# An eight-core interaction tower: GpSimd's share of units 2 to 13, the second tile's gathers and split, and two blocks of the first h

## The chip, the cores and the metric

The kernel runs on the eight cores of one Trainium2 chip, each with 256 of the 2048 rows of the batch and no exchange between cores. The time is the device time of the slowest core in microseconds. A core has TensorE (PE in the profile; PEld is its weight load), VectorE (DVE), ScalarE (ACT), GpSimd (POOL) and SyncE (SP, which here only issues DMAs). They run their own instruction lists in order and meet through semaphores.

## What is computed

39 tables of embeddings with 16 values each are looked up by id, giving x0 of [rows, 39, 16]. Two layers of pairwise products follow, then three dense layers. Cut to what matters:

```python
z0 = einsum('bid,bjd->bdij', x0, x0).reshape(B, D, 39 * 39)
cur0 = relu(einsum('bdk,kl->bld', z0, W0))             # 128 rows: next_h (64), direct0 (64)
next_h, direct0 = split(cur0, 2, axis=1)
z1 = einsum('bid,bjd->bdij', x0, next_h).reshape(B, D, 39 * 64)
cur1 = relu(einsum('bdk,kl->bld', z1, W1))             # 128 rows
z = sum(concatenate([direct0, cur1], axis=1), axis=-1) # over the 16 values
h = relu(concatenate([z, dense_ctx], axis=1) @ W_top1 + b_top1)
y = relu(h @ W_top2 + b_top2) @ W_top3
```

## The kernel before

A core's rows are two tiles of 128. A tile is cut into four chunks of 4 embedding dimensions by 128 rows, 512 columns, so there are eight chunks (0 to 3 of the first tile, 4 to 7 of the second). For a chunk the products of layer 0 are two *units* of kind `B` (three and four blocks of up to 117 rows by 512 columns), those of layer 1 are five units of kind `O` (four blocks of 128 by 512 each). `UNITS` lists all 56 in the order in which every engine takes them: chunk 0's B units (0, 1), then for each chunk c the two B units of c + 1 and the five O units of c. So units 2, 3 are chunk 1's B, 4 to 8 chunk 0's O, 9, 10 chunk 2's B, 11 to 15 chunk 1's O, 16, 17 chunk 3's B, 18 to 22 chunk 2's O, 23, 24 chunk 4's B, and so on to 55. `SLOT[c]` is the first unit behind the O units of chunk c - 1: 2, 9, 16, ...

For a unit, PE spreads rows of x over the partitions by a matmul into one of four PSUM banks (L836). DVE multiplies the bank with `aa` (B: shifted copies of x) or `vv` (O: copies of h) into `zz`, a ring of five (L642), and PE contracts each block with its weights into `cur` (L865). A letter per block says how:

- `f`: PE contracts `zz` in fp32 as it is, two instructions a block.
- `p`: ACT rounds the block to `ph` (L480), POOL subtracts to get the remainder `pl` (L386), PE contracts high with high, high with low and low with high: three fast passes.
- `d`: the same three passes, but DVE multiplies in the PSUM bank (L650), ACT rounds it to `dh` (L487), DVE subtracts to `dl` (L656). The bank comes free for the spread of unit u + 4 only after `dl` of unit u.

`contract` takes a unit's blocks in the order f, d, p. `SLOT_WAYS` holds the letters for the B units of a chunk and the O units of the chunk before it.

Around the units: h of chunk c is made by ACT (`make_h`, L470) from the last B unit of c, and SP lays it out in `vv` by four DMAs of 256 KB that repeat each row eight times (`lay_h`, L347). `aa` of a chunk comes from PE (`copy_x` L811, ACT `take_x` L445, `copy_a` L818, ACT `take_a` L455) and three DMAs (`lay_aa`, L354). POOL gathers embedding rows by indirect DMA, one per table (L376): 15 for the first tile, the other 24 tables of which are looked up by matmul, and 39 for the second tile, dealt out among units 2 to 13 ahead of `rests(u)` by `GATHER_COUNTS`. The embeddings are split into three bf16 parts before they are transposed: high part by ACT (L434), rest by DVE or POOL (L599, L391), middle by ACT (L441), third by DVE or POOL (L604, L396). The second tile's split (`ALL`) is 640 columns wide; DVE does its rest and third part behind units 16 and 18, and PE's transposes for chunk 4 (`copy_x(4)`, at unit 16) wait for it. POOL adds the two halves of w0 (L411) after the first tile's split; DVE makes the low parts of w0 and w1 (L737, L740).

Ring and order limits that matter: product u waits until unit u - 5 is contracted; remainders `ph`/`pl` have a ring of four; POOL has one list, in which gathers, splits and remainders follow each other.

Of the kernel before, what the change touches and what calls it, by code (L numbers as in the profile page):

```python
# [31 lines left out]
Q = D // DQ  # L32
# [19 lines left out]
    + [(["pff", "pfff"], ["ffff", "pfff", "ffff", "pfff", "ffff"])]  # L52
    + [(["pfd", "pfff"], ["ppfd", "ppfd", "ppfd", "pppd", "pppd"])]
# [5 lines left out]
AHEAD = 4  # L59
ZRING, PRING, DRING = 5, 4, 4  # L60
# [3 lines left out]
def units():  # L64
# [5 lines left out]
    for c in range(CHUNKS):  # L70
# [17 lines left out]
           for ways, _ in SLOT_WAYS[:CHUNKS])  # L88
# [18 lines left out]
W0_AT, W1_AT = FIRST_B[1], FIRST_O[0]  # L107
# [8 lines left out]
GATHER_COUNTS = {2: 8, 3: 3, 5: 7, 7: 5, 9: 5, 10: 2, 11: 3, 12: 3, 13: 3}  # L116
GATHERS_AT = {u: (sum(GATHER_COUNTS[w] for w in GATHER_COUNTS if w < u), sum(GATHER_COUNTS[w] for w in GATHER_COUNTS if w <= u))
              for u in GATHER_COUNTS}
assert sum(GATHER_COUNTS.values()) == F

# [55 lines left out]
def build(nc, ids, ids_small, tables, small, sel_x, sel_hi, lo_steps, w0a, w0b, w1, dense_t, wts, wt3, b1, b2, out):  # L176
# [3 lines left out]
    with ctx:  # L180
# [107 lines left out]
        MLPS, AA, HL = 5, 16 * (V0 - 1), 16 * V1  # L288
# [5 lines left out]
        SELI = SELO + T1 * 128  # L294

# [3 lines left out]
        SPLITS_DVE = [(2, "rest"), (3, "rest"), (ALL, "rest"), (ALL, "third")]  # L299
        SPLITS_POOL = [(0, "rest"), (1, "rest"), (0, "third"), (1, "third"), (2, "third"), (3, "third")]  # L300
# [20 lines left out]
        with nc.Block() as block:  # L321

            @block.sync
            def _(sp):
# [48 lines left out]
            def _(pool):  # L373
# [36 lines left out]
                pool.wait_ge(w0_in, 32)  # L410
                nc.gpsimd.tensor_tensor(w0[0:ROWS0, :, :], w0[0:ROWS0, :, :], w0t[0:ROWS0, :, :], ALU.add).then_inc(w0_added, 1)  # L411
                for u in range(U):
                    for f in range(*GATHERS_AT.get(u, (0, 0))):
                        gather(1, f)
                    rests(u)

            @block.scalar
            def _(act):
# [17 lines left out]
                def split_middle(k):  # L436
                    if k < 2:
# [667 lines left out]
```

## Time and profile before

| | |
|---|---|
| three runs | 257.03, 257.17, 258.27 us, median 257.17 |
| profiled execution | 257.65 us; its slowest core spans 255.8 us, the others 250.0 to 255.5 |
| busy, slowest core | PE 221.7 us (87%), DVE 205.2 (80%), POOL 201.6 (79%), ACT 113.4 (44%) |
| POOL | 141.6 us remainders in 51, 54.7 us gathers in 54 |
| DVE | 75.0 + 29.0 us products in 56, 20.7 + 24.4 us for `d` blocks |

The profile is that of the slowest core in one execution. Times are from the start of its span. The granted clock of PE is given in parts of 2.4 GHz: 0.50 is 1.2 GHz. In a timeline row the first number is the start, the second the length, and the bracket at the end tells how long the engine had been idle and what released it; `x4` are four instructions of one kind merged.

### The profile page before, as it was taken

Reading aid. Unit: us, or ns where it says so; the run is one execution under the profiler, and the core shown is the slowest. Engines: PE = TensorE matmul, PEld = TensorE weight load, DVE = VectorE, ACT = ScalarE, POOL = GpSimd, SP = SyncE. Lnnn points to the kernel's source line nnn. Section 1 sums busy time; section 2 is a strip of 40 time slices with the busy share of each in tenths; the row PEclk is TensorE's granted clock in tenths of the full one; section 3 lists DMA queues with packets and bytes.
Section 4 is the critical chain, followed back from the end, with each engine's and each line's share of the span. In section 5 each row is a group of like instructions: output and inputs, shape, how many; then the busy total and the mean of one; then the engine's idle time right before and its main releaser. Section 6 shows DMA issues by size and latency. Waiting matters only on the chain.

```text
span 255.8 us, 2470 instructions; the slowest of 8 cores (250.0 to 255.8 us)
## 1 busy us (share of the span) xinstructions
PE 221.7 (87%) x832; PEld 141.7 (55%) x843; DVE 205.2 (80%) x192; ACT 113.4 (44%) x147; POOL 201.6 (79%) x116
## 2 busy tenths in 40 slices
PE   4985899449999967729999899987999999998995
PEld 1683344124445544414776577565657777786674
DVE  5359399398787735999979987999999889999812
ACT  2711482012234702056715863672478457636502
POOL 4735978977888889579787999794999969949920
PEclk9998899956999979986999999999999999999999
DMA  5992002705860480000280074038004800800000
GB/s 94 260 324 50 3 8 31 145 5 135 170 152 9 116 157 13 0 0 0 89 177 13 0 176 103 1 102 165 10 0 126 151 3 7 151 9 0 0 0 1
DMA packets 11496, 18.90 MB, mean 74 GB/s; under 512 B 2712, under 2 KB 4642, under 8 KB 11228
## 3 DMA queue, kind: packets, MB, share of 16 engines
q1 hardware_dynamic: 9756, 18.30, 31.1%
q0 software_dynamic: 1728, 0.45, 2.2%
q8 instruction: 6, 0.10, 0.2%
q14 instruction: 6, 0.05, 0.1%
HBM read 6.04 MB, written 0.00 MB: 24 GB/s over the span
## 4 chain that ended last, share of the span: by engine, by line
POOL 26%; DVE 25%; PE 21%; issue 14%; SPq 5%; DMA 5%; ACT 2%; DVEq 0%; ACTq 0%; POOLq 0%
POOL emb L376 16%; DVE zz L642 14%; PE cur L865 13%; POOL pl L386 9%; DVE spread L650 4%; PE spread L795 3%; DMA vv<-s0h 3%; SPq L347 3%; SPq L354 3%; DMA aa<-aa 2%; DVE dl L656 1%; DVE feat L689 1%; DVE half L686 1%; PE spread L918 1%; POOL w L411 1%
## 5 line engine op out<-in xcount | busy, mean ns | idle before, releaser
L386 POOL TENSOR_TENSOR pl<-zz,ph 128x1536 fp32r<-128x1536 f32 (+4 forms) x51 | 141.6, 2805 | 20.5 <-ACT ph L480 20.3
L480 ACT ACTIVATE ph<-zz 128x1536 fp32r<-128x1536 f32 (+4 forms) x51 | 61.8, 1211 | 87.2 <-DVE zz L642 72.8
L642 DVE TENSOR_TENSOR zz<-spread,vv 128x1536 f32<-128x1536 f32 (+1 forms) x40 | 75.0, 1880 | 10.5 <-DMA vv<-s0h 7.7
L376 POOL DMA_INDIRECT emb<-in_tbl,ids_s x54 | 54.7, 1013 | 22.3 <-issue 13.7
L865 PE MATMUL cur<-ph,w1h 128*128 128x512 f32 x102 | 44.2, 433 | 6.3 <-POOL pl L386 6.3
L865 PE MATMUL cur<-pl,w1h 128*128 128x512 f32 x102 | 40.4, 396 | 0.0
L865 PE MATMUL cur<-ph,w1l 128*128 128x512 f32 x102 | 40.3, 395 | 0.0
L642 DVE TENSOR_TENSOR zz<-spread,aa 117x1536 f32<-117x1536 f32 (+2 forms) x16 | 29.0, 1818 | 7.5 <-DMA aa<-aa 3.1
L865 PE MATMUL cur<-zz,w 117*128 117x512 f32 x64 | 32.3, 631 | 0.2 <-DVE zz L642 0.2
L865 PE MATMUL cur<-zz,w1s 128*128 128x512 f32 x56 | 28.7, 636 | 0.1
L865 PEld LDWEIGHTS cur<-ph,w1h 128*128 128x128 f32 x102 | 19.3, 189 | 15.2 <-POOL pl L386 9.9
L656 DVE TENSOR_TENSOR dl<-spread,dh 128x512 fp32r<-128x512 f32 (+1 forms) x36 | 24.4, 679 | 0.6 <-issue 0.6
L865 PEld LDWEIGHTS cur<-ph,w1l 128*128 128x128 f32 x102 | 19.4, 190 | 5.5 <-issue 1.7
L487 ACT ACTIVATE dh<-spread 128x512 fp32r<-128x512 f32 (+1 forms) x36 | 21.2, 588 | 2.1 <-DVE spread L650 1.1
L865 PEld LDWEIGHTS cur<-pl,w1h 128*128 128x128 f32 x102 | 19.4, 190 | 4.5
L650 DVE TENSOR_TENSOR spread<-spread,vv 128x512 f32<-128x512 f32 x30 | 20.7, 689 | 0.2
L865 PE MATMUL cur<-dh,w1h 128*128 128x512 f32 x30 | 17.8, 595 | 2.3 <-DVE sum L665 1.3
L836 PE MATMUL spread<-xs,selx 128*128 128x512 bf16 (+1 forms) x46 | 18.1, 401 | 1.9 <-DVE dl L656 1.5
L865 PEld LDWEIGHTS cur<-zz,w 117*128 117x128 f32 x64 | 12.4, 205 | 9.6 <-issue 8.7
L865 PEld LDWEIGHTS cur<-zz,w1s 128*128 128x128 f32 x56 | 11.8, 211 | 9.6 <-issue 8.3
L599 DVE TENSOR_TENSOR rest<-emb,parts 128x160 f32<-128x160 f32 (+1 forms) x3 | 9.1, 3026 | 6.8 <-ACT parts L434 6.8
L836 PEld LDWEIGHTS spread<-xs,selx 128*128 128x128 bf16 (+1 forms) x56 | 6.1, 109 | 14.3 <-issue 8.4
(109 smaller groups left out, 259.7 us busy)
## 6 DMA issues: line engine op xcount, KB each, us to landing
vv<-s0h SPq DMA_DIRECT2D x32, 256.0 KB
aa<-aa SPq DMA_DIRECT2D x18, 234.0 KB
w1s<-in_w SPq DMA_DIRECT2D x1, 1280.0 KB
wt<-in_wts SPq DMA_DIRECT2D x1, 1024.0 KB
vv<-in_small SPq DMA_DIRECT2D x4, 240.0 KB
emb<-in_tbl,ids_s POOLq DMA_INDIRECT x54
aa<-in_small SPq DMA_DIRECT2D x2, 240.0 KB
w<-in_w0a SPq DMA_DIRECT2D x1, 448.0 KB
```

Source lines behind the costliest of these rows:

```text
L347: sp.dma_start(vv[:, c % 2, v, :], rows).then_inc(h_laid, 16)
L354: sp.dma_start(aa[0:ROWS0, v, :], aa[at:at + ROWS0, V0 - 1, :]).then_inc(aa_laid, 16)
L376: nc.gpsimd.indirect_dma_start(emb[:, t, f, :], None, tables[f], bass.IndirectOffsetOnAxis(ap=ids_s[:, t, f:f + 1], axis=0),).then_inc(row ...
L386: nc.gpsimd.tensor_tensor(pl[0:rows, p, 0:n, :], zz[0:rows, u % ZRING, 0:n, :], ph[0:rows, p, 0:n, :].bitcast(f32), ALU.subtract).then_inc ...
L480: nc.scalar.activation(ph[0:rows, p, 0:n, :], zz[0:rows, u % ZRING, 0:n, :], ACT.Copy).then_inc(high_p, 1)
L487: nc.scalar.activation(dh[0:rows, d % DRING, :], spread[u % AHEAD][0:rows, :], ACT.Copy).then_inc(high_d, 1)
L599: nc.vector.tensor_tensor(rest_of(k), emb_of(k), part(0, k), ALU.subtract).then_inc(low_split, 1)
L642: nc.vector.tensor_tensor(zz[0:rows, u % ZRING, 0:n, :], one, other, ALU.mult).then_inc(zz_made, 1)
L650: nc.vector.tensor_tensor(bank, bank, other_of(u, whole(u)), ALU.mult).then_inc(d_made, 1)
L656: nc.vector.tensor_tensor(dl[0:rows, d % DRING, :], spread[u % AHEAD][0:rows, :], dh[0:rows, d % DRING, :].bitcast(f32), ALU.subtract).the ...
L836: nc.tensor.matmul(spread[u % AHEAD][0:rows, :], selx[:, at:at + rows], xs[:, c % Q, :], start=True, stop=True).then_inc(spreads_made, 1)
L865: last = nc.tensor.matmul(acc[:, :], w[0:rows, :], x[0:rows, :], start=first and n == 0, stop=final and n == len(terms) - 1)
```

## The change

- `SLOT_WAYS`: units 2 to 13 have no `p` block any more. Units 2, 3 are all `f`; units 4 to 8 are `fffd`; 9 and 10 are `ffd`, `fffd`; 11 to 13 `fffd`, 14 `ppfd`, 15 `pppd` as before. In all 67 `f`, 107 `p`, 42 `d` instead of 60, 120, 36, and 42 remainders on POOL instead of 51.
- Gathers of the second tile: all ahead of the first remainder in POOL's list, in portions that wait for finished units (`GATES`).
- The second tile's rest and third part move from DVE to POOL, behind remainders 14 and 15; ACT's middle part one unit earlier.
- The sum of w0's halves moves from POOL to DVE, ahead of its splits of the first tile; the low part of w0 from before unit 2's product to before unit 5's.
- h of chunk 0: blocks 0 and 1 are spread by an fp32 matmul with a selection each and copied by ACT, SP lays only blocks 2 and 3. The transposes for chunk 2 move behind this, from unit 2 to unit 4, and `copy_a(2)` behind unit 4's contraction.

```diff
 SLOT_WAYS = (
     [(["fff", "ffff"], None)]
-    + [(["pff", "pfff"], ["ffff", "pfff", "ffff", "pfff", "ffff"])]
-    + [(["pfd", "pfff"], ["ppfd", "ppfd", "ppfd", "pppd", "pppd"])]
+    + [(["fff", "ffff"], ["fffd"] * T1)]
+    + [(["ffd", "fffd"], ["fffd", "fffd", "fffd", "ppfd", "pppd"])]
...
+BY_PE = 2
...
-W0_AT, W1_AT = FIRST_B[1], FIRST_O[0]
+W0_AT, W1_AT = FIRST_O[0] + 1, FIRST_O[0]
...
-GATHER_COUNTS = {2: 8, 3: 3, 5: 7, 7: 5, 9: 5, 10: 2, 11: 3, 12: 3, 13: 3}
...
+GATES = [(0, 9), (2, 5), (4, 3), (5, 3), (6, 3), (7, 2), (8, 3), (9, 3), (10, 2), (11, 3), (12, 3)]
...
+        laid_to = lambda c: 16 * (V1 * (c + 1) - BY_PE)
...
                def lay_h(c):
-                    for v in range(V1):
+                    for v in range(0 if c else BY_PE, V1):
...
                split_last(3)
-                pool.wait_ge(w0_in, 32)
-                nc.gpsimd.tensor_tensor(w0[0:ROWS0, :, :], w0[0:ROWS0, :, :], w0t[0:ROWS0, :, :], ALU.add).then_inc(w0_added, 1)
+                at = 0
+                for units_done, n in GATES:
+                    if units_done:
+
+                        pool.wait_ge(groups_done, units_done)
+                    for f in range(at, at + n):
+                        gather(1, f)
+                    at += n
                 for u in range(U):
-                    for f in range(*GATHERS_AT.get(u, (0, 0))):
-                        gather(1, f)
                     rests(u)
+                    if u == SLOT[Q - 3] + SPLIT_AT + 3:
+                        split_rest(ALL)
+                    if u == SLOT[Q - 3] + SPLIT_AT + 4:
+                        split_last(ALL)
...
+                def take_h(v):
+                    act.wait_ge(h_spreads_made, v + 1)
+                    nc.scalar.activation(vv[:, 0, v, :], h_bank(v)[:, :], ACT.Copy).then_inc(h_spreads_taken, 1)
...
                     if u == B0:
                         make_h(0)
+                        for v in range(BY_PE):
+                            take_h(v)
...
-                        if u == SLOT[c] + AHEAD - 1:
+                        if u == SLOT[c] + (AHEAD - 1 if c else 2):
                             take_x(c + 2)
-                        if u == SLOT[c] + AHEAD:
+                        if u == SLOT[c] + (AHEAD if c else 3):
                             take_a(c + 2)
...
-                    if u == SLOT[Q - 3] + SPLIT_AT + 2 + AHEAD:
+                    if u == SLOT[Q - 3] + SPLIT_AT + 1 + AHEAD:
                         split_middle(ALL)
...
                    else:
-                        dve.wait_ge(h_laid, HL * (c + 1))
+                        dve.wait_ge(h_laid, laid_to(c))
+                        if c == 0:
+                            dve.wait_ge(h_spreads_taken, BY_PE)
...
                 for q in range(BANKFULS):
                     pick(q)
+                dve.wait_ge(w0_in, 32)
+                nc.vector.tensor_tensor(w0[0:ROWS0, :, :], w0[0:ROWS0, :, :], w0t[0:ROWS0, :, :], ALU.add).then_inc(w0_added, 1)
                 split_rest(2)
...
-                    if u == SLOT[Q - 3] + SPLIT_AT + 1 + AHEAD:
-                        split_rest(ALL)
-                    if u == SLOT[Q - 3] + SPLIT_AT + 3 + AHEAD:
-                        split_last(ALL)
...
+                def spread_h(v):
+
+                    at = SELH + 2 * 128 * v
+                    nc.tensor.matmul(h_bank(v)[:, :], selx[H:L, at:at + 2 * 128].bitcast(f32), hh,
+                                     start=True, stop=True).then_inc(h_spreads_made, 1)
...
-                        if u == SLOT[c]:
+                        if u == SLOT[c] and c:
                             copy_x(c + 2)
-                        if u == SLOT[c] + 2:
+                        if u == SLOT[0] + 1 and c == 0:
+
+                            pe.wait_ge(h_made, 1)
+                            pe.wait_ge(copies_taken, 4)
+                            for v in range(BY_PE):
+                                spread_h(v)
+                        if u == SLOT[0] + 2 and c == 0:
+
+                            pe.wait_ge(h_spreads_taken, BY_PE)
+                            copy_x(2)
+                        if u == SLOT[c] + 2 and c:
                             copy_a(c + 2)
...
                     contract(u)
+                    if u == SLOT[0] + 2:
+                        copy_a(2)
```

## Rows read from the trace of the kernel before

**Rows 1.** The page, chain of waits that ended last, by engine.
```profile
POOL 26%; DVE 25%; PE 21%; issue 14%; SPq 5%; DMA 5%; ACT 2%; DVEq 0%; ACTq 0%; POOLq 0%
```

**Rows 2.** Stretches: length, busy PE, PEld, DVE, ACT, POOL; clock, DMA share, GB/s.
```profile
51.50:61.30 9.80, 6.50 (x10) 3.02 (x11) 9.80 (x6) 3.05 (x5) 7.80 (x8) 0.50 0.15 32
92.20:95.30 3.10, 3.10 (x8) 2.32 (x8) 1.19 (x2) 0.00 (x0) 2.49 (x3) 0.50 0.85 180
...
131.20:242.20 111.00, 105.77 (x446) 74.83 (x452) 106.22 (x101) 64.02 (x77) 97.31 (x33) 1.00 0.30 64
```

**Rows 3.** Timeline, 95 to 114 us, POOL, DVE and PE: start, length, what.
```profile
95.56 10.49 POOL L386 TENSOR_TENSOR pl<-zz,ph 128x1024 fp32r<-128x1024 f32 x4
...
98.89 8.22 DVE L599 TENSOR_TENSOR rest<-emb,parts 128x640 f32<-128x640 f32 x1 [5.50 <-ACT parts L434]
...
111.62 1.90 DVE L604 TENSOR_TENSOR parts<-rest,parts 128x640 bf16<-128x640 f32 x1
...
113.57 0.61 PE L811 MATMUL copied_x<-selx,parts 128*128 128x128 bf16 x4 [6.12 <-DVE parts L604]
```

**Rows 4.** Timeline of PE, pitch of fp32 passes and of fast passes.
```profile
67.05 0.19 PEld L865 LDWEIGHTS cur<-zz,w1s 128*128 128x128 f32 x1 [0.24 <-issue]
67.48 0.19 PEld L865 LDWEIGHTS cur<-zz,w1s 128*128 128x128 f32 x1 [0.24 <-issue]
...
86.58 0.39 PE L865 MATMUL cur<-pl,w1h 128*128 128x512 f32 x1
...
87.27 0.39 PE L865 MATMUL cur<-pl,w1h 128*128 128x512 f32 x1
```

**Rows 5.** Groups by shape: busy us, mean ns of one; idle before, releasers.
```profile
L386 POOL TENSOR_TENSOR pl<-zz,ph 128x1536 fp32r<-128x1536 f32 x30 | 105.1, 3537 | 14.7 <-ACT ph L480 14.7
L376 POOL DMA_INDIRECT emb<-in_tbl,ids_s x54 | 54.7, 1013 | 22.3 <-issue 13.7 <-DVE emb L593 5.8 <-DMA ids_s<-in_ids 2.6
...
L650 DVE TENSOR_TENSOR spread<-spread,vv 128x512 f32<-128x512 f32 x30 | 20.7, 689 | 0.2
L656 DVE TENSOR_TENSOR dl<-spread,dh 128x512 fp32r<-128x512 f32 x30 | 20.4, 679 | 0.6 <-issue 0.6
...
L411 POOL TENSOR_TENSOR w<-w,zz 117x896 f32<-117x896 f32 x1 | 2.1, 2078 | 0.0
```

**Rows 6.** Timeline of the head and of chunk 0, 27 to 52 us.
```profile
27.95 0.43 DVE L599 TENSOR_TENSOR rest<-emb,parts 128x160 f32<-128x160 f32 x1 [1.10 <-ACT parts L434]
...
38.33 1.08 DVE L737 TENSOR_TENSOR w0l<-w,w0h 117x896 fp32r<-117x896 f32 x1
...
41.26 0.59 ACT L470 ACTIVATE s0h<-cur 64x512 f32<-64x512 f32 x1 [2.99 <-PE cur L865]
...
44.06 2.81 DVE L740 TENSOR_TENSOR w1l<-w1s,w1h 128x2560 fp32r<-128x2560 f32 x1
...
48.01 0.94 POOL L376 DMA_INDIRECT emb<-in_tbl,ids_s  x1 [0.30 <-issue]
...
51.22 8.89 DVE L642 TENSOR_TENSOR zz<-spread,vv 128x2048 f32<-128x2048 f32 x4 [4.35 <-DMA vv<-s0h]
...
51.55 0.80 PE L865 MATMUL cur<-ph,w0h 117*128 117x512 f32 x1 [3.69 <-POOL pl L386]
```

**Rows 7.** The stretch in which h of chunk 0 is laid; columns as in rows 2.
```profile
41.90:47.10 5.20, 5.20 (x18) 2.49 (x17) 4.97 (x3) 1.24 (x2) 5.02 (x3) 1.00 0.70 105
```

**Rows 8.** Timeline, from aa of chunk 2 to products 9 and 11.
```profile
57.77 0.60 ACT L455 ACTIVATE aa<-copied_a 126x512 f32<-126x512 f32 x1 [0.78 <-issue]
...
64.34 1.23 DVE L642 TENSOR_TENSOR zz<-spread,aa 117x1024 f32<-117x1024 f32 x1 [1.45 <-DMA aa<-aa]
...
71.30 1.76 DVE L642 TENSOR_TENSOR zz<-spread,vv 128x1536 f32<-128x1536 f32 x1 [1.59 <-DMA vv<-s0h]
```

**Rows 9.** Timeline, product and remainder of unit 23.
```profile
131.18 1.76 DVE L642 TENSOR_TENSOR zz<-spread,aa 117x1536 f32<-117x1536 f32 x1 [1.61 <-DMA aa<-aa]
...
134.12 2.41 POOL L386 TENSOR_TENSOR pl<-zz,ph 117x1024 fp32r<-117x1024 f32 x1 [1.19 <-ACT ph L480]
```

More of the change, by code:

```diff
@@ L113 @@
 GATHER_PICKS = {LOOKED + 7: 1, LOOKED + 9: 2, LOOKED + 10: 3, LOOKED + 11: 4, LOOKED + 12: 5, LOOKED + 13: 6, LOOKED + 14: 7}
[L116 to L119 removed]
+GATES = [(0, 9), (2, 5), (4, 3), (5, 3), (6, 3), (7, 2), (8, 3), (9, 3), (10, 2), (11, 3), (12, 3)]
+assert sum(n for _, n in GATES) == F
 BLOCKS = [-(-VOCAB[f] // LO) for f in ORDER[:LOOKED]]
@@ L278, in build @@
         aa_laid, h_laid = sem("aa_laid"), sem("h_laid")
+        h_spreads_made, h_spreads_taken = sem("h_spreads_made"), sem("h_spreads_taken")
         shift_made, shift_by_dve, shift_by_act = sem("shift_made"), sem("shift_by_dve"), sem("shift_by_act")
@@ L294, in build @@
         SELI = SELO + T1 * 128
+        SELH = SELI + 128
         SPLITS_ACT = [(0, "first"), (1, "first"), (0, "second"), (2, "first"), (1, "second"), (3, "first"),
                       (2, "second"), (3, "second"), (ALL, "first"), (ALL, "second")]
-        SPLITS_DVE = [(2, "rest"), (3, "rest"), (ALL, "rest"), (ALL, "third")]
-        SPLITS_POOL = [(0, "rest"), (1, "rest"), (0, "third"), (1, "third"), (2, "third"), (3, "third")]
+        SPLITS_DVE = [(2, "rest"), (3, "rest")]
+        SPLITS_POOL = [(0, "rest"), (1, "rest"), (0, "third"), (1, "third"), (2, "third"), (3, "third"), (ALL, "rest"), (ALL, "third")]
         split_by_act = lambda k, what: SPLITS_ACT.index((k, what)) + 1
@@ L599, in split_rest @@
                     nc.vector.tensor_tensor(rest_of(k), emb_of(k), part(0, k), ALU.subtract).then_inc(low_split, 1)
-                def split_last(k):
-                    dve.wait_ge(high_split, split_by_act(k, "second"))
-                    nc.vector.tensor_tensor(part(2, k), rest_of(k), part(1, k), ALU.subtract).then_inc(low_split, 1)
                 def take_shifts(c):
@@ L799, in copy_x @@
                 def copy_x(c):
-                    if c // Q:
-                        pe.wait_ge(low_split, split_by_dve(ALL, "third"))
-                    else:
-                        pe.wait_ge(low_split_pool, split_by_pool(3, "third"))
+                    pe.wait_ge(low_split_pool, split_by_pool(ALL if c // Q else 3, "third"))
                     if c:
@@ L1037, in _selections @@
         at += 128
-    x[:, at:] = np.eye(128)
+    x[:, at:at + 128] = np.eye(128)
+    at += 128
+    for v in range(BY_PE):
+        for m in range(128):
+            x[H + J1 * v + m // A1, at + 2 * (128 * v + m) + 1] = 1
     return x
```

11 lines of the change are left out of this document (7 added, 4 removed).

## The prediction

> **What bounds the kernel now.** I read the chain of waits first, then the stretches, then the timeline of one stretch. The chain names GpSimd first, 26% of the span, ahead of DVE and PE [rows 1]. The stretches say where. From 131.2 to 242.2 us DVE is busy for 106.2 of 111.0 us, PE for 105.8 and POOL for 97.3 [rows 2]: three engines nearly full, DVE fullest, and this part of the program isn't edited. Before it stand unit 0 (33 us) to unit 22, and the waste is there. In 51.5 to 61.3 us PE is busy 6.5 of 9.8 us at a granted clock of 0.50, which is 1.2 GHz, and 92.2 to 95.3 us are at 1.2 GHz too [rows 2]. Around 100 us DVE holds a single instruction, the split of the second tile's remainder: it starts at 98.89 us and lasts 8.22 us, behind four GpSimd subtractions in a row that end at 106.05 us; PE then sits idle for 6.12 us before the transposes at 113.57 us, released by the third part [rows 3]. The queue behind it all is POOL's: 54 gathers at 1.01 us and their gaps [rows 5], with the remainders `pl` of units 2 to 16 in between.
>
> **Units of account.** An `f` block costs PE two passes at a pitch of 0.43 us, so 0.86 us; a `p` or `d` block costs three at 0.23 (0.69 us from the first of them to the next block's), so 0.685 [rows 4]. A spread is one such pass, 0.22. On DVE a product of three whole blocks is 1.75 us, and a `d` block adds a product of 0.69 and a rest of 0.68 [rows 5], 0.60 each by the distance of their starts, so a unit with a `d` takes 2.95 us. POOL's remainder of three blocks is 3.54 us [rows 5], an undisturbed gather 0.94 plus a gap of 0.30 [rows 6].
>
> **Removed, units 2 to 15.** 13 `p` blocks in nine instructions leave POOL: 13 by 1.18 (a third of 3.54) is 15.3 us, and a little more because most of the nine are short. The w0 sum leaves it too, 2.08 us [rows 5]. PE gets 7 more `f`, 13 fewer `p` and 6 more `d`: 6.0 less 8.9 plus 4.1, +1.2 us. DVE gets six blocks as `d` in place of whole ones: 6 by (1.20 less 0.53), +4.0 us, and loses 10.1 us of splitting [rows 3].
>
> **Head.** The w0 sum on DVE should cost what the low part of w0 does, 1.08 us [rows 6]. It stands ahead of the split of groups 2 and 3, where DVE idles for 1.10 us [rows 6], so it is free if it runs at once. It reads two SBUF tensors while POOL splits groups 0 and 1, and the 8.22 us of [rows 3] show what such a pair does. I bound it at 0 to 1.5 us and take 1.0, nearer to the blocked row. POOL's own 2.08 us ended before the first product and freed no one else. So all of chunk 0 moves 1.0 us later.
> The Trainium skill ("SBUF — State Buffer", section "SBUF: two separate sides") has the port pair locked for one whole instruction, the loser blocked: by that the sum loses one POOL step at most, half a microsecond. The trace disagrees in part, since 8.22 us spans three boundaries between POOL instructions.
>
> **Chunk 0's h.** It was ready at 41.85 us and its four copies let DVE start at 51.22 [rows 6]; in 41.9 to 47.1 us the queues moved 5.2 by 105 GB/s, 0.55 MB of the 1.0 [rows 7]. Two copies are 0.5 MB and land some 5.4 us after h: 42.85 plus 5.4 is 48.3 us. The other two blocks are two fp32 matmuls (1.72 us) behind unit 2 and two copies of 0.6 on ACT: PE ends unit 2 at 45.5, the spreads at 47.5, ACT at 48.3. DVE, with the low part of w1 (2.81 us) behind it, is free at 47.9. Three ends within half a microsecond: unit 4's product at 48.4 instead of 51.22. Bounds: 47.9 if both are early, 50.5 if the DMAs land with their old tail.
> The wait that this adds on PE (h spread, then `h_spreads_taken` ahead of the transposes of chunk 2) has nothing late behind it: PE does unit 3 (four `f`, to 50.9) in between.
>
> **A new wait.** Units 4 to 8 now carry a `d`. PE lays spread 8 into unit 4's bank only after unit 4's low part, and DVE makes that after the low part of w0 (1.08) and product 5: 48.4 + 1.75 + 0.6 + 1.08 + 1.75 + 0.6 is 54.2. PE stands from 50.9 to 54.2, 3.3 us. Before it stood 3.69 us there and then ran at 1.2 GHz to 61.3 [rows 2, 6]; another idle of 2.6 us was followed by 3.1 us of it [rows 2]. Half clock for 3 to 7 us costs half of that; I take 2.4 (bounds 0 and 5).
>
> **Units 4 to 15 on PE.** Unit 4 starts at 54.3 and ends at 60.2, four units of 3.5 (three `f`, one `d`, a spread) to 74.4, unit 9 to 77.4 with the transposes, unit 10 to 80.9, 11 to 84.8, 12 to 88.3, 13 to 91.8. DVE stays ahead at 2.95 a unit, with waits of 1 to 2 us for `aa` and `vv`: ACT's `aa` of chunk 2 ends at 61.0 instead of 58.37, product 9 followed it by 6.0 us and product 11 by 12.9 [rows 8], giving 67 and 73.9. ACT does block in `take_a(2)` until unit 4 ends, with `dh` of unit 6 queued behind it and DVE's rest and product behind that; DVE is 4 us ahead there, so it costs nothing.
> The gathers: 39 by 1.24 is 48.5 us from 31 us, but each portion waits for a unit. From unit 4 on portions (3.7 us) and units (3.5) keep step, and the last begins when unit 11 ends: 84.8 plus 3.7 is 88.5, against 95.5 before.
>
> **Second tile.** Rows land 2 us later, ACT's high part ends at 91.8, POOL's rest takes 640/1536 of 3.54 plus overhead, 1.7 us (bounds 1.5 and 2.3), to 93.5; remainder 15 to 97.0; third part to 98.7. PE is at unit 15's `p` blocks at 95.8, waits 1.2, ends at 99.1 and transposes at once, where it stood until 113.57 before. No 6 us of idle, no 1.2 GHz after it.
> The Trainium skill ("GPSIMD Engine Reference", section 4.1 Engine selection) puts two-input elementwise work at about twice the time on GpSimd and so on VectorE, which speaks against this edit; here DVE took 8.22 and 1.90 us for it, so the measurement decides.
>
> **From unit 16.** POOL runs without a gap: 16 to 100, 17 to 102.4, 18 from 102.4, then 3.5 each, unit 22 to 119.9, unit 23 from 119.9 instead of 134.12, 14.2 us earlier [rows 9]. DVE: product 18 at 96.5 (h of chunk 2 laid), then at the ring's pace; ACT takes `aa` of chunk 4 at 106.6, DVE's fold of tile 0 ends by 115, product 23 at 115 instead of 131.18, 16.2 earlier [rows 9]. After that everything shifts as one. DVE's lead over POOL grows by 2 us and can hide a part of POOL's waits; PE, 95% busy there, follows POOL. I carry 15.3, between 14.2 and 16.2. Span 255.8 less 15.3 is 240.5. The profiled execution took 257.65, 1.85 more than its span: 242.35, and against the median 257.17 of the three runs 241.9. **Forecast 242.0.**
>
> **Rivals.**
> 1. *Only the stalls go, not the queue.* Half clock lasts the full 10 us as in [rows 2] (2.5 more), the DMAs keep their tail (2 more), and the rest and third part on POOL wait on the port as DVE did (up to 3 each). That gives back 3 to 9 us: 245 to 251. For it: DVE's products 16 and 18 wait for data in my walk as well. Against: each needs its own bad luck.
> 2. *More than forecast.* No drop of the clock after 50.9 (2.4), the w0 sum free (1.0), DVE's three folds falling in POOL's gaps (its feature fold of tile 0 waited there too): 236 to 239.
> 3. *Slower: the fp32 units at 1.2 GHz.* With no short work in units 4 to 12 and gates tied to them, a clock that doesn't recover makes each unit 7.0 and holds back gathers, split and chunk 4. Nine units by 3.5 is 31 us, less the 2.4 counted: 270. It decides from about 35 us at half clock. Against: the clock was full from 131.2 to 242.2 us with PE busy 95%, and PE is as busy in these units; it came back after 3.1 and 10 us [rows 2].
> 4. *POOL was no bound.* If only the 6.12 us before the transposes go, with a little clock: 250. The row of 8.22 us on DVE speaks for it, the gap of 9.4 us behind h against it.
>
> **Chances.** Forecast (239 to 245) 0.58; first rival with the fourth (245 to 251) 0.24; second 0.12; third 0.04; nothing measurable 0.02. Range 236 to 250: it takes in the second rival, the forecast and most of the first. A measurement of this kernel tells about 0.5% from no change. Faster by more 0.93, within 0.03, slower 0.04.
>
> **What would show it.** Unit 4's product at 48 to 49 us; PE's idle near 51 of about 3 us and what clock follows; the last gather near 88; no POOL wait of PE before unit 14; transposes of chunk 4 near 99; product 23 near 115; from there to the end the same 124.6 us as before. Wrong if PE runs at 1.2 GHz past 65 us, if DVE's w0 sum lasts over 2 us, if POOL's split takes over 2.5, or if the late part stretches because the three engines meet in another phase.

## The result: 1% faster, not 6%

| | median | runs | against before, with its 95% interval |
|---|---|---|---|
| before | 257.62 us | 257.03 to 258.27 | |
| after | 255.3 us | 254.23 to 264.6 | 0.9895 [0.9847, 0.9944] |

In some executions one die of the chip is granted a lower clock and ends later: 264.6 us is such a one, the ratios compare executions without it, and e2, e4 and e7 below had too few of these for a ratio.

The forecast was 242.0 us in a range of 236 to 250, so the time lies 5 us above the range. The profiled execution of the changed kernel took 255.5 us. First the page of its slowest core, busy times and then the chain of waits that ended last:

```profile
PE 224.1 (88%) x840; PEld 141.3 (56%) x840; DVE 205.2 (81%) x203; ACT 110.4 (43%) x146; POOL 184.9 (73%) x108
...
PE 37%; DVE 32%; issue 11%; POOL 7%; DMA 3%; ACT 3%; another core or an unknown queue 3%; SPq 2%; DVEq 0%; POOLq 0%; ACTq 0%
```

POOL's share of the chain has fallen from 26% [rows 1] to 7%, and its busy time from 201.6 to 184.9 us: the queue that I had named as the bound is one no longer. PE and DVE took its place. The same execution, core by core (span from the first to the last instruction, mean granted clock):

```profile
core 0: 253.9 us, clock 0.960
core 1: 249.5 us, clock 0.973
core 2: 246.4 us, clock 0.972
core 3: 250.2 us, clock 0.980
core 4: 248.2 us, clock 0.979
core 5: 240.3 us, clock 0.993
core 6: 248.5 us, clock 0.973
core 7: 241.5 us, clock 0.986
die 0 (median of its cores): 249.9 us, clock 0.972
die 1 (median of its cores): 244.9 us, clock 0.982
```

Before, the cores lay within 5.8 us of each other (250.0 to 255.8) with die medians of 255.1 and 251.5. Now they spread over 13.6 us. The median core gained 5 to 7 us, core 5 gained 10.9 and stands at the forecast span of 240.5, and the slowest gained 1.9. The metric reads only the last one. So there are two questions: what the walk (my forecast's path through the program, unit by unit) missed on every core, and what makes one core so much later than another. From the timeline of each core of this execution I read where products 4, 18 and 23 start, the last gather, and the fold of tile 0 ahead of product 23 (its additions `half` and `feat`):

| core | product 4 | last gather | product 18 | fold | product 23 | span |
|---|---|---|---|---|---|---|
| my walk | 48.4 | 88.5 | 96.5 | ends by 115 | 115 | 240.5 |
| 0 | 49.64 | 95.31 | 99.94 | 8.06 + 0.28 | 129.40 | 253.9 |
| 1 | 51.08 | 92.12 | 100.12 | 1.17 + 3.48 | 123.33 | 249.5 |
| 2 | 50.28 | 94.22 | 99.06 | 0.45 + 3.47 | 120.61 | 246.4 |
| 3 | 51.92 | 94.41 | 98.99 | 1.08 + 3.49 | 124.70 | 250.2 |
| 4 | 46.17 | 88.86 | 95.23 | 10.80 + 0.28 | 122.92 | 248.2 |
| 5 | 46.23 | 86.96 | 93.22 | 0.47 + 3.47 | 114.02 | 240.3 |
| 6 | 46.21 | 89.69 | 94.40 | 9.14 + 0.28 | 123.89 | 248.5 |
| 7 | 46.34 | 85.69 | 92.46 | 2.27 + 3.48 | 116.25 | 241.5 |

Product 18 comes 4.0 us early to 3.6 late by the walk, in two groups: one die starts product 4 3.3 to 5.8 us before the other, and 1.8 to 3.5 us of that is there at product 0 (30.96 to 31.22 against 33.02 to 34.44). Then the fold. Before, it lasted 3.9 us on cores 0, 1, 4 and 7 (0.41 and 3.47 on core 0) and 6.9 to 7.1 on the other four. Now it lasts 3.9 to 5.8 on five cores and 8.3 to 11.1 on three. The mean over the cores rose only from 5.4 to 6.5. Core 0 has the late h and a long fold.

Core 0's timeline shows the way there. PE (start, length, what; the bracket is the idle time before it and its releaser):

```profile
55.45 0.61 PE L854 MATMUL spread<-xs,selx 128*128 128x512 bf16 x1 [5.14 <-DVE dl L673]
...
87.33 4.24 PE L883 MATMUL cur<-zz,w1s 128*128 128x512 f32 x6 [1.90 <-DVE sum L679]
...
106.79 0.79 PE L883 MATMUL cur<-ph,w1h 128*128 128x512 f32 x1 [3.20 <-POOL pl L389]
```

And what the clock did in and behind these three waits (stretches with the columns of [rows 2]):

```profile
50.30:55.40 5.10, 0.01 (x1) 0.00 (x0) 5.07 (x6) 0.60 (x1) 2.83 (x3) 0.91 0.06 6
55.50:62.10 6.60, 6.60 (x14) 3.22 (x15) 5.09 (x5) 1.08 (x2) 0.00 (x0) 0.56 0.00 0
87.30:91.50 4.20, 4.17 (x7) 1.80 (x8) 4.20 (x5) 2.75 (x5) 0.57 (x1) 0.66 0.42 121
106.80:112.00 5.20, 5.20 (x15) 3.73 (x16) 1.21 (x2) 1.01 (x2) 5.20 (x4) 0.50 0.00 0
129.40:240.40 111.00, 103.75 (x444) 73.41 (x444) 106.10 (x102) 64.01 (x77) 95.88 (x32) 1.00 0.28 59
```

Each wait of PE is followed by a stretch that is wholly or mostly at 1.2 GHz; the third and the fourth row together are 9.4 us of work at a clock of 0.66 and 0.50. The last row is the late part, as full as before [rows 2].

Core 0's DVE, from product 22 to product 23:

```profile
118.71 1.74 DVE L659 TENSOR_TENSOR zz<-spread,vv 128x1536 f32<-128x1536 f32 x1
120.48 0.70 DVE L667 TENSOR_TENSOR spread<-spread,vv 128x512 f32<-128x512 f32 x1
121.09 8.06 DVE L703 TENSOR_TENSOR half<-s0h 64x256 f32<-64x256 f32 x1
129.19 0.28 DVE L706 TENSOR_TENSOR feat<-half 64x128 f32<-64x128 f32 x1
129.40 1.74 DVE L659 TENSOR_TENSOR zz<-spread,aa 117x1536 f32<-117x1536 f32 x1
```

and POOL beside it, with the moved split ahead of its row:

```profile
101.48 1.85 POOL L394 TENSOR_TENSOR rest<-emb,parts 128x640 f32<-128x640 f32 x1 [2.84 <-ACT parts L445]
103.28 3.46 POOL L389 TENSOR_TENSOR pl<-zz,ph 128x1536 fp32r<-128x1536 f32 x1
106.68 1.41 POOL L399 TENSOR_TENSOR parts<-rest,parts 128x640 bf16<-128x640 f32 x1
108.03 20.84 POOL L389 TENSOR_TENSOR pl<-zz,ph 117x512 fp32r<-117x512 f32 x7
```

Product 22 came 4.6 us earlier than before (123.28), product 23 only 1.8. Between them a 64x256 addition of two SBUF tensors took 8.06 us. POOL's row of seven remainders has no gap and ends at 108.03 + 20.84 = 128.87; the addition ends at 129.15, 0.28 us later, which is what `feat` takes when nothing is in its way.

### The profile page after: what moved, and what is told of

It is laid out like the page before. It is cut to its first block, busy times and chain, and to the rows that moved or that the text cites. A ratio compares the mean times of both kernels' runs of the same rounds, so it can differ in the third digit from the quotient of the medians.

```text
span 253.9 us, 2478 instructions; the slowest of 8 cores (240.3 to 253.9 us)
## 1 busy us (share of the span) xinstructions
PE 224.1 (88%) x840; PEld 141.3 (56%) x840; DVE 205.2 (81%) x203; ACT 110.4 (43%) x146; POOL 184.9 (73%) x108
## 4 chain that ended last, share of the span: by engine, by line
PE 37%; DVE 32%; issue 11%; POOL 7%; DMA 3%; ACT 3%; another core or an unknown queue 3%; SPq 2%; DVEq 0%; POOLq 0%; ACTq 0%
PE cur L883 28%; DVE zz L659 16%; DVE spread L667 4%; POOL pl L389 4%; DVE half L703 4%; PE spread L810 3%; DVE dl L673 2%; DMA emb<-in_tbl,ids_s 2%; PE spread L854 2%; POOL rest L394 2%; DVE feat L706 1%; SPq L350 1%; POOL emb L379 1%; DMA ids_t<-in_ids_small 1%
## 5 line engine op out<-in xcount | busy, mean ns | idle before, releaser
L389 POOL TENSOR_TENSOR pl<-zz,ph 128x1536 fp32r<-128x1536 f32 (+3 forms) x42 | 125.0, 3011 | 15.7 <-ACT ph L498 15.6
L379 POOL DMA_INDIRECT emb<-in_tbl,ids_s x54 | 52.6, 974 | 38.9 <-PE cur L883 17.8
L498 ACT ACTIVATE ph<-zz 128x1536 fp32r<-128x1536 f32 (+3 forms) x42 | 54.2, 1293 | 58.1 <-DVE zz L659 51.5
L883 PE MATMUL cur<-ph,w1h 128*128 128x512 f32 x93 | 39.8, 427 | 4.5 <-POOL pl L389 4.5
L883 PE MATMUL cur<-pl,w1h 128*128 128x512 f32 x93 | 37.1, 399 | 0.0
L883 PE MATMUL cur<-zz,w1s 128*128 128x512 f32 x64 | 34.1, 661 | 1.9 <-DVE sum L679 1.9
L505 ACT ACTIVATE dh<-spread 128x512 fp32r<-128x512 f32 (+1 forms) x42 | 24.7, 589 | 23.1 <-issue 16.2
L673 DVE TENSOR_TENSOR dl<-spread,dh 128x512 fp32r<-128x512 f32 (+1 forms) x42 | 28.6, 680 | 4.8 <-ACT dh L505 4.7
L659 DVE TENSOR_TENSOR zz<-spread,aa 117x1536 f32<-117x1536 f32 (+2 forms) x16 | 28.5, 1785 | 2.7 <-PE spread L854 1.4
L883 PE MATMUL cur<-dh,w1h 128*128 128x512 f32 x35 | 22.9, 655 | 3.2 <-DVE sum L682 2.2
L667 DVE TENSOR_TENSOR spread<-spread,vv 128x512 f32<-128x512 f32 x35 | 24.1, 690 | 0.2
L883 PEld LDWEIGHTS cur<-ph,w1h 128*128 128x128 f32 x93 | 17.8, 192 | 11.2 <-POOL pl L389 6.3
L883 PE MATMUL cur<-dl,w1h 128*128 128x512 f32 x35 | 13.8, 396 | 0.0
```

Source lines behind the costliest of these rows:

```text
L379: nc.gpsimd.indirect_dma_start(emb[:, t, f, :], None, tables[f], bass.IndirectOffsetOnAxis(ap=ids_s[:, t, f:f + 1], axis=0),).then_inc(row ...
L389: nc.gpsimd.tensor_tensor(pl[0:rows, p, 0:n, :], zz[0:rows, u % ZRING, 0:n, :], ph[0:rows, p, 0:n, :].bitcast(f32), ALU.subtract).then_inc ...
L498: nc.scalar.activation(ph[0:rows, p, 0:n, :], zz[0:rows, u % ZRING, 0:n, :], ACT.Copy).then_inc(high_p, 1)
L505: nc.scalar.activation(dh[0:rows, d % DRING, :], spread[u % AHEAD][0:rows, :], ACT.Copy).then_inc(high_d, 1)
L659: nc.vector.tensor_tensor(zz[0:rows, u % ZRING, 0:n, :], one, other, ALU.mult).then_inc(zz_made, 1)
L667: nc.vector.tensor_tensor(bank, bank, other_of(u, whole(u)), ALU.mult).then_inc(d_made, 1)
```

## The experiments

Two theories stood. *A, the fold*: with POOL's row unbroken, DVE's additions of two SBUF tensors wait for it, and this holds the slowest core. *B, unit 4's `d` block*: the stall of 5.14 us and the low clock behind it, with the gates tied to it, hold units 4 to 15. Smaller suspects were the order of DVE's sums and the gates themselves.

The medians are of the slowest core, and which core that is changes from one execution to the next. So this table stands beside them: the segments of one profiled execution of each kernel, as means over its eight cores, from the starts of the products in the timelines (us).

```
                      product 4   4 to 9   4 to 18   18 to 23   23 to end   span, mean   median time
my walk                  48.4      18.6     48.1       18.5       125.5        240.5        242.0
before                   49.8      13.3     56.9       21.9       124.6        253.3        257.6
after                    48.5      18.5     48.2       25.2       125.4        247.3        255.3
e1 folds on POOL         48.5      18.5     48.1       22.3       123.1        242.0        245.9
e6 first fold            48.4      18.6     47.8       22.1       126.7        245.0        251.8
b1 before + folds        49.5      13.3     56.9       20.9       121.8        249.1        254.2
e2 unit 4 no d           48.6      14.8     43.3       24.1       125.1        241.2        248.0
e7 clock partly held     48.9      17.5     46.7       26.0       125.0        246.6        252.9
e3 sum early             48.9      18.8     48.6       24.5       125.4        247.3        255.1
a1 h by DMA              51.5      18.8     48.2       25.7       124.8        250.1        257.4
b2 before + split        49.5      13.4     48.0       28.5       124.7        250.7        255.7
b3 split + folds         49.5      13.3     48.4       21.7       122.2        241.8        247.8
e8 e1 and e2             48.5      14.8     43.4       22.0       122.4        236.2        243.6
```

**e1: the three folds on POOL.** The changed kernel with three folds (both sums of the first tile, the first of the second) taken from DVE:

```diff
+                def fold_pool(t, sums, feat, rows, made, number, done):
+                    pool.wait_ge(made, Q * (t + 1))
+                    nc.gpsimd.tensor_tensor(half[0:rows, :], sums[0:rows, 0:CHUNK // 2], sums[0:rows, CHUNK // 2:CHUNK],
+                                            ALU.add).then_inc(halves_pool, 1)
...
+                    if u == LAST_B[Q - 1] + 1 + AHEAD:
+                        fold_pool(0, sum0, feat0, H, sums0_made, 1, feat0_made)
...
-                    if u == LAST_B[Q - 1] + 1 + AHEAD:
-                        fold(0, sum0, feat0, H, sums0_made, 1, feat0_made)
```

> The changed kernel with the three folds of sums that fall among units (tile 0's layer 0 and layer 1, tile 1's layer 0; two additions each) moved from VectorE to GpSimd, behind remainders 22, 35 and 50. Theory: VectorE's additions of two SBUF tensors wait until GpSimd's row of remainders lets them in; in the changed kernel's slowest core the first fold took 8.06 + 0.28 us (4 us before the change), and that ate 4.5 us of the gain. Then the slowest core falls by the first fold's excess and about 4 us for each of the other two where VectorE is the limit: 243 to 248 us, and no core shows a wait of more than 1 us there. Rival: PE and GpSimd are as full as VectorE behind unit 16, GpSimd gets 3.6 us more work, and the time stays at 253 to 256.

Measured: 245.9 us, 0.9533 [0.9506, 0.956], spans 238.6 to 245.3. POOL on the slowest core, core 6:

```profile
126.35 0.78 POOL L403 TENSOR_TENSOR half<-s0h 64x256 f32<-64x256 f32 x1
127.21 0.45 POOL L406 TENSOR_TENSOR feat<-half 64x128 f32<-64x128 f32 x1
```

1.2 us on POOL does what took 8.3 to 11.1 on three cores of DVE; product 23 starts at 115.7 to 121.4 on all eight, and the spread of the cores is 6.7 us instead of 13.6. The median comes down by 9.4 us, the mean span by 5.3: 2.9 of it between products 18 and 23, 2.3 behind. That is in the range I had set.

**e6: the first fold alone.** As e1, with only the call for tile 0's first sum moved.

> The changed kernel with the first fold alone (tile 0's layer 0) on GpSimd, behind remainder 22; the two later folds stay on VectorE. All three moved gave 245.9 us, the changed kernel 255.3. Theory: the first fold is a draw on every core, 4 us on some and 8.3 to 11 on others, and the slowest core is one that drew it; it alone is worth 5 to 6 us, the two later ones (5.4 us on every core in every kernel) 3 to 4. So 249 to 251. Rival (the later folds, which are always slow, carry the gain): 253 to 255.

Measured: 251.75 us, 0.9749 [0.9705, 0.9793], 3.6 less than after. The other two folds, which take 5.4 us each on DVE on every core of the changed kernel (2.05 + 3.44 at 218.9 us on core 0), bring the remaining 5.8. I had expected the shares the other way round; by the mean spans they are 2.3 and 3.0. So this is two effects: the first fold, which the change had lengthened, and two that were there before and which nobody had to keep on DVE.

**b1: the same three folds on POOL in the kernel before**, to separate the edit from the change.

> The kernel before, with the same three folds moved from VectorE to GpSimd. Theory (folds are a cost of their own, in both kernels): 3 folds of 3.9, 5.4 and 5.5 us leave VectorE, the fullest engine behind unit 23, so 247 to 251 us. Rival (the folds only hurt where GpSimd's queue is full, that is after the change): 255 to 258, no change.

Measured: 254.17 us, 0.9874 [0.9843, 0.9905], between my two expectations. By the ratio the edit is worth 3.2 us there, against 9.4 in the changed kernel. In the mean of the cores the two are closer: 4.3 us here (253.3 to 249.1), 5.3 there. So most of what the folds cost a mean core was there before. With the change came the long first fold on some cores, and the time is that of such a core. Between products 18 and 23 the edit gives 1.0 us here and 2.9 there. In the kernel before, core 0's product 23 waited another 1.61 us for `aa` behind its fold [rows 9], so part of the fold was hidden.

**e2: unit 4 without its `d` block.**

```diff
-    + [(["fff", "ffff"], ["fffd"] * T1)]
+    + [(["fff", "ffff"], ["ffff"] + ["fffd"] * (T1 - 1))]
```

> The changed kernel with unit 4 all f (ffff in place of fffd). Theory: PE idles 5.1 us near 50 us because unit 4's d block holds up spread 8 behind the low part of w0 and product 5, and then runs at 1.2 GHz for 7 us. Without the d block PE starts unit 4 right behind its product: idle near 50 us at most 1.5 us, no 1.2 GHz stretch there, product 9 some 4 to 6 us earlier, and the time 249 to 252 us, less than the sum as the gates and the later waits take a part back. Rival (what was lost there is hidden by the wait for the h of chunk 1 and by the folds): product 9 moves by under 2 us and the time by under 1.

Measured: 248.02 us (247.44 to 259.37), 7.3 less than after. Core 0, the PE row that stood for 5.14 us:

```profile
48.84 0.39 PE L854 MATMUL spread<-xs,selx 128*128 128x512 bf16 x1 [0.36 <-DVE zz L659]
```

On all eight cores product 9 now follows product 4 by 14.8 us, against 16.8 to 19.7, and product 18 by 43.3 (mean) against 48.2. One letter buys 3.7 us by unit 9, a little less than I had expected, and 4.9 by unit 18. The time fell by more than expected. Core 2 still had a fold of 10.79 + 0.28.

**e7: the stall kept, the clock held up where possible.** 14 matmuls on scratch data ahead of the spread that waits. They leave the stall as it is: on core 4 that spread starts at 52.09 us, at 51.98 in the changed kernel.

```diff
+                    if u == SLOT[0] + 2:
+                        pe.wait_ge(h_spreads_taken, BY_PE)
+                        keep_warm(copied_a, selx, 14)
```

> The changed kernel with 14 matmuls of 512 columns without use on PE ahead of spread 8 (3.1 us), in the wait for unit 4's low part. They add work and take away idle time, so they tell the clock from the wait: the wait itself stays (unit 4 can't start before 55 us). Theory (half of the loss near 50 us is the clock): no stretch at 1.2 GHz behind it, unit 4 takes 3.5 instead of 6.2 us, product 9 comes 2 to 3 us earlier, 252 to 254 us, with the first fold still a draw. Rival (the wait alone is what costs): product 9 where it was, 255 to 257.

Measured: 252.92 us (251.05 to 262.69), 2.4 less than after. Product 9 follows product 4 by 17.5 us instead of 18.5, where I had expected 2 to 3 us, and product 18 by 46.7 instead of 48.2. But the clock was held only in part. Core 4 and then core 0, behind the stall:

```profile
52.10:58.00 5.90, 5.90 (x20) 3.16 (x21) 5.65 (x6) 2.76 (x5) 1.38 (x2) 1.00 0.02 2
58.70:62.00 3.30, 3.30 (x9) 1.83 (x10) 3.30 (x4) 1.08 (x2) 0.00 (x0) 0.58 0.00 0
```

Cores 1 and 3 were at a low clock too, from 46 us on (0.57 in 46 to 54 us on core 1). On the five cores that stayed at full clock from product 4 to product 9 (2, 4, 5, 6 and 7), product 18 follows product 4 by 45.7 us in the mean. So the clock is between 1.4 and 2.5 us of the 4.9 that unit 4's `d` costs, a third to a half, and the waiting itself the rest. The executions of this kernel scatter more than the difference, so the share is rough.

**e3: the sum ahead of product 11.** In the changed kernel DVE's `add_up1(0)` stands behind product 13, and PE waits for it at unit 11 (the row at 87.33 us above).

```diff
+                    if u == FIRST_O[1]:
+                        add_up1(0)
```

> The changed kernel with VectorE's sum of chunk 0's layer 1 ahead of product 11 instead of behind product 13. Theory: PE can't start unit 11 (same PSUM bank) until that sum is read, it waited 1.9 us at 85.4 us and then ran at 1.2 GHz for 4 us; unit 12 ends 6 us late and with it the last three gathers, which wait for 12 finished units. With the sum early PE starts unit 11 right behind unit 10: unit 12's start goes from 92.6 to 87 to 89 us, the last gather from 95.3 to 90 to 92, product 20 from 111.5 to 105 or so, and the time to 250 to 253. Rival (the gathers' gate costs nothing, GpSimd has room there): product 20 moves by under 2 us.

Measured: 255.08 us, 0.9823 [0.9778, 0.9869] of the kernel before beside it, so 0 to 0.7% better than after. The way from product 4 to product 18 doesn't shrink (48.6 against 48.2), and the last gather is issued at 90.4 us in the mean of the cores, 90.9 before the edit: the rival was right. The wait at unit 11 is gone on all eight cores, but PE's next one, for POOL's remainder of unit 15 behind the split, grew from 3.6 to 4.5 us in the mean. The slowest core had a late h (product 4 at 51.43) and a fold of 8.54 + 0.28.

**a1: all of h by DMA again**, the rest of the change kept (`BY_PE = 0`, the waits on the spreads dropped).

> The changed kernel with h of chunk 0 laid by four DMAs again, no fp32 spread by PE, no copies by ScalarE; the transposes of chunk 2 stay at unit 4. In the changed kernel product 4 followed product 0 by 16.6 us in the slowest core and by 15.1 to 17.5 in the others, before the change by 18.1. Theory: two DMAs less is worth about 2 us there, and PE idles that much longer ahead of unit 4: 256.5 to 258.5. Rival (unit 4 waits for its d block anyway and the matmuls cost PE 1.7 us for nothing): 254 to 256.

Measured: 257.44 us, 0.9947 [0.9912, 0.9983], 2.1 more than after. PE on core 0:

```profile
56.37 0.61 PE L849 MATMUL spread<-xs,selx 128*128 128x512 bf16 x1 [8.76 <-DVE dl L668]
```

The two blocks by matmul do what they should: without them product 4 comes 3.0 us later in the mean, PE stands 8.76 us here, not 5.14, and the segments behind keep their length within 0.6 us.

**b2: only the split on POOL**, in the kernel before: both instructions behind remainders 14 and 15, ACT's middle part a unit earlier, gathers and ways as they were.

```diff
+                    if u == SLOT[Q - 3] + SPLIT_AT + 3:
+                        split_rest(ALL)
+                    if u == SLOT[Q - 3] + SPLIT_AT + 4:
+                        split_last(ALL)
```

> The kernel before with one part of the change: the second tile's rest and third part on GpSimd, behind remainders 14 and 15, ScalarE's middle part one unit earlier. Theory of the prediction (VectorE's 8.22 us behind four remainders and PE's 6.1 us behind them are an own cost): product 18 comes 3 to 5 us earlier than 109.2, the time 252 to 255. Rival (GpSimd's queue is the limit there, and 3.3 us more on it take back what VectorE gains): 256 to 259.

Measured: 255.71 us, 0.9928 [0.9899, 0.9957]. Product 18 starts at 95.7 to 100.3 us instead of 104.3 to 109.2, and the way there from product 4 takes 48.0 us: the same as in the whole change. That is 8.9 us less than before, where I had expected 3 to 5. So on this way the split alone brings as much as the whole change. Then seven of the eight cores have a fold of 11.0, and 18 to 23 takes 28.5 us, the longest of all. Core 4, DVE:

```profile
118.65 10.79 DVE L690 TENSOR_TENSOR half<-s0h 64x256 f32<-64x256 f32 x1
129.47 0.28 DVE L693 TENSOR_TENSOR feat<-half 64x128 f32<-64x128 f32 x1
```

and its POOL:

```profile
109.51 19.65 POOL L386 TENSOR_TENSOR pl<-zz,ph 117x1024 fp32r<-117x1024 f32 x6
```

The row ends at 129.16, the addition at 129.44: 0.28 behind it, as on core 0 of the changed kernel. This is theory A in the kernel before with one edit, and it names its source within the change: the moved split.

**b3: split and folds on POOL in the kernel before** (b1 and b2 together).

> The kernel before with the second tile's split on GpSimd, as in the run with that part alone (255.7 us, where product 18 came 7 us earlier and seven of eight cores then lost 10.8 us in the first fold), and the three folds on GpSimd too. Theory: the split's gain is real and the fold swallowed it, so both together are worth more than the sum of 2 and 3.6 us: 245 to 248. Rival (they add up): 251 to 253.

Measured: 247.78 us, 0.9594 [0.9554, 0.9635]. Alone the edits gave some 2 and 3 us, together 10 (in the mean of the cores 2.6, 4.3 and 11.6). The split's gain was there all along; the fold gave it back. That is 7.5 us better than the whole change, with two short edits.

**e4: all 39 gathers at once**, `GATES = [(0, 39)]`, since POOL waits for gates in the changed kernel (page of waits: who waited for whom, us in total, times, longest):

```profile
POOL emb L379 <- PE cur L883: 17.8, 5, 8.5
```

> The changed kernel with all 39 gathers issued at once behind the first tile's, no waits for finished units. In the changed kernel's slowest core the last three waited until 92.8 us and GpSimd idled 17.8 us on gates. Theory: the last gather is issued near 80 us, the split's rest runs when unit 14 is rounded, PE doesn't wait for remainder 15 (3.2 us) and product 20 comes 6 to 9 us earlier; the first fold's draw takes a part, 249 to 253 us. Rival (early gathers disturb the layout of h and aa in the DMA queues, which is what portions would avoid): products 4, 9 and 11 come later by 1 to 3 us and the time is 254 to 258.

Measured: 285.46 us (281.69 to 300.71), by far the slowest, and neither of my two expectations. Cores 0 and 2 end at 255 us, cores 1 and 3 at 280, and the other four at 237 to 242:

```profile
core 1: 280.1 us, clock 0.909
...
core 5: 237.2 us, clock 0.993
```

On those four, product 20 starts at 97.7 to 98.9 us, against 101.1 to 104.8 on the early die of the changed kernel, and POOL's rest of the split at 88.4 to 89.6 instead of 92.0 to 95.9. PE's wait at unit 15 is gone on all eight cores. On core 1 every engine but POOL stands for long stretches. Its ACT:

```profile
86.36 0.60 ACT L488 ACTIVATE vv<-copied_a 128x512 f32<-128x512 f32 x1 [29.96 <-remote]
```

It is one of the copies of h. PE had ended the matmul that it reads at 65.19 us, and no releaser in the trace accounts for the rest of those 30 us; POOL meanwhile issues a gather each 1.21 us, the last near 79. The gates cost POOL 17.8 us of waiting in five waits on core 0 and are worth it. What the other engines wait for in e4 isn't settled: spreading the same 39 over two portions, or over queues, wasn't tried.

**e5b: folds, unit 4, the sum early, and w0's low part back ahead of unit 2's product.**

> The changed kernel with everything at once: three folds on GpSimd, unit 4 all f, the sum of chunk 0 ahead of product 11, and the low part of w0 at its old place ahead of product 2. Theory: folds (9.4 us alone) and unit 4 (7.3 us alone) lie in different stretches, behind unit 22 and at units 4 to 9; they add up except where both removed the same draw of the first fold: 238 to 241 us. Rival (with both gone PE is the limit, 225 us of work at full clock plus the head's waits): 242 to 245.

Measured: 244.44 us (241.77 to 246.7), 0.9424 [0.9364, 0.9485], so the rival was right here. **e8: only the first two of these.**

> The changed kernel with the two edits that paid: three folds on GpSimd and unit 4 all f, nothing else (the run with everything, 244.4, also had VectorE's sum early and the low part of w0 ahead of product 2). Theory: the sum early did nothing by itself and the low part of w0 ahead of product 2 makes a late core later, so this gives 240 to 243. Rival: the same as with everything, 243 to 246.

Measured: 243.63 us (242.29 to 244.85), 0.9417 [0.9376, 0.9457], spans 232.1 to 241.7. This too is the rival's value, the same as with everything: the last two edits of e5b neither add nor cost anything that can be measured. It is the best median here, 14 us under the kernel before. Its page:

```profile
PE 221.0 (91%) x839; PEld 140.1 (58%) x839; DVE 185.5 (77%) x195; ACT 110.2 (46%) x145; POOL 188.1 (78%) x114
...
PE 45%; DVE 15%; DMA 9%; POOL 9%; issue 8%; SPq 7%; another core or an unknown queue 3%; ACT 2%; DVEq 0%; ACTq 0%; POOLq 0%
```

DVE is busy for 19.7 us less than in the changed kernel, nearly all of it folds (8.3, 5.4 and 5.5 us on core 0 there), and PE, at 91% and 45% of the chain, is now the fullest engine. In the mean of the cores the two edits add up (5.3 and 6.1 alone, 11.1 together); in the time of the slowest core they don't (9.4 and 7.3, together 11.7).

## Why the prediction was wrong

The table splits the miss. The mean core's span is 247.3 against 240.5 forecast: 0.1 us of the 6.8 is product 4, 0.1 the way to product 18, 6.7 the way from 18 to 23, and -0.1 the rest. The slowest core is 6.6 above the mean: 1.2 by product 4, 2.1 by the way to 18, 4.2 from 18 to 23, and -0.9 behind. The forecast took neither into account.

**From unit 16: the step that failed.** "DVE: product 18 at 96.5 (h of chunk 2 laid), then at the ring's pace [...] DVE's fold of tile 0 ends by 115, product 23 at 115". I gave this way 18.5 us and never set it beside the 21.9 that it took before (products 18 and 23, 109.24 and 131.18 on core 0). With the first fold off DVE altogether it takes 22.1 to 22.3 (e6, e1), so some 3.7 us were missing apart from the fold: even the best core, 5, needed 20.8. There too PE stood at unit 15 for the remainder behind POOL's rest, where the forecast had "waits 1.2"; core 5's timeline:

```profile
98.46 0.51 PE L883 MATMUL cur<-ph,w1h 128*128 128x512 f32 x1 [3.16 <-POOL pl L389]
```

On the eight cores this wait is 2.0 to 6.0 us, 3.6 in the mean, and POOL's rest starts at 92.0 to 101.5 us instead of the 91.8 of my walk. In e4, where the wait is gone, the way from 18 to 23 takes 20.1 to 20.5 us on seven cores although their fold lasts 6.1 to 6.6 us. So the wait is worth about 2 us of the 3.7; what the rest is stays open.

The other 3.0 in the mean, and 5.5 to 7.3 on cores 0, 4 and 6 (27.7 to 29.5 less 22.2), are the fold. I had the row of 8.22 us [rows 3], and named its cause, but priced by it only instructions that the change moves and not one that stays. I even booked "POOL runs without a gap" as a gain. This is core 0's timeline of the kernel before at that place, POOL and then DVE:

```profile
125.93 7.00 POOL L386 TENSOR_TENSOR pl<-zz,ph 128x1536 fp32r<-128x1536 f32 x2 [1.70 <-ACT ph L480]
...
123.28 1.74 DVE L642 TENSOR_TENSOR zz<-spread,vv 128x1536 f32<-128x1536 f32 x1
...
125.66 0.41 DVE L686 TENSOR_TENSOR half<-s0h 64x256 f32<-64x256 f32 x1
126.10 3.47 DVE L689 TENSOR_TENSOR feat<-half 64x128 f32<-64x128 f32 x1
```

POOL had stood idle for 1.70 us, and `half` slipped through before it. On core 2 it came just too late and waited for one remainder, again POOL and then DVE:

```profile
124.08 7.13 POOL L386 TENSOR_TENSOR pl<-zz,ph 128x1536 fp32r<-128x1536 f32 x2 [0.58 <-ACT ph L480]
...
124.23 3.62 DVE L686 TENSOR_TENSOR half<-s0h 64x256 f32<-64x256 f32 x1
```

No `half` of tile 0 took more than 3.62 us before. The moved split closed the gaps, and then it took up to 10.80. b2 brings the long fold about with that edit alone, b3 takes it away again, and e1 and e6 take it away in the changed kernel.

**A new wait, and units 4 to 15: right in the mean, short on the slowest core.** PE stood for 5.14 us, not 3.3, and then worked at 1.2 GHz for some 6 us; for the clock I had 2.4, and e7 gives 1.4 to 2.5. That product 9 would follow product 4 by 18.6 us was in my walk (67 less 48.4, measured 18.5), and before it was 13.3: I wrote down a loss of 5 us there without asking what it bought. e2 gives the answer: nothing, since without unit 4's `d` all later segments keep their length or shrink. I overlooked unit 11's wait for `add_up1(0)` (1.90 us and on core 0 a low clock after it), but e3 shows it to be worth nothing by itself.

**POOL's queue as the bound: true only in part.** Its share of the chain did go from 26 to 7%. But 15.3 us of remainders taken off it in units 2 to 15 gave nothing by product 18 that the split alone doesn't give (48.2 and 48.0). With the stall gone, e2 is 4.7 us shorter there than the split alone (43.3 against 48.0). That comes from the remainders, the new place of the gathers or both; no run parts them. My fourth rival had this half right: what counted was the hole around the split.

**Chunk 0's h: right in the mean, wrong as one number.** 48.4 lies between two cases: 46.2 to 46.3 us on one die and 49.6 to 51.9 on the other, partly beyond my bound of 50.5. Part of it, 1.8 to 3.5 us, stands at product 0 already. Before, too, the dies differed (48.2 to 48.6, 50.4 to 52.0), and I had read the page of one core only. The edit is worth 3.0 us by product 4 and 2.1 by the medians (a1).

**Right.** The w0 sum on DVE took 1.40 us; product 0 came 0.1 us earlier on core 0 and 0.1 to 1.5 us later on the others, within the bound of 1.5. POOL's split took 1.85 and 1.41 us (1.7 forecast) instead of 8.22 and 1.90. From product 23 to the end it is 124.5 us on core 0, 124.6 before.

**The rivals.** None reached 255.3 us. The first, up to 251, came nearest: more low clock than I had booked, and a wait on the port, though not where I put it, on POOL's split, but on DVE's fold. The second named the fold as a possible gain, with the sign wrong. The third didn't happen, as the clock came back within 7 us each time.

The Trainium skill ("SBUF — State Buffer", section "SBUF: two separate sides") has the port pair that VectorE and GpSimd share held for the whole instruction of whichever started first, the other fully blocked. `feat` agrees (3.47 to 3.49 us where it waits, one remainder of 3.5). `half` of 8.06, 9.14 and 10.80 us is longer than one: it passed two or three boundaries between remainders. My working in the forecast took the wait as one POOL step at most. By that the two additions would last about 7 us at most, as the trace of the kernel before showed on four cores, and core 0 would have ended 1.3 us earlier.

## What to carry to other kernels

In such a kernel, price a DVE instruction that reads two SBUF tensors by what POOL does beside it, not by its size: before closing up POOL's queue, list every such instruction and give the short ones to POOL (the first fold: 3.9 or 7 us before, up to 11.1 after, 1.2 on POOL). Set each segment of a walk beside what the same segment took before, on every core and not only on the page's, since the slowest of eight decides and an edit that looks small alone (b1, b2) can be worth up to twice as much in company. Test a bundle's parts one by one: here two short edits (b3) beat the whole bundle by 7.5 us.

## What I had not expected of the hardware

- A DVE addition that waits for POOL's row can be passed over at several boundaries. In the changed kernel the three long ones ended 0.27 to 0.28 us after the row of remainders (128.87, 122.40 and 123.37 us on cores 0, 4 and 6), that is at its first gap, while on core 1 the same addition got in at the next boundary (1.17 us). What decides between the two isn't known.
- DVE's sums with an input in PSUM ran in 0.68 us beside the same row of POOL (118.10 us on core 0), so of the two kinds only the one with two SBUF inputs waited.
- 39 indirect gathers in a row on POOL left four cores at 237 to 242 us, two at 255 and two at 280, with waits up to 30 us that no releaser explains.
